# A four-stage order of the attention units, and the cell phase written out, in a one-core transformer and recurrent-cell kernel

**Profiler page.** One profiled execution on the slowest core, in us unless ns is written; L12 is line 12 of the kernel. 1 busy time (PEld: TensorE's weight loads), 2 busy tenths in 40 slices (PEclk: granted clock), 3 DMA queues, 4 the chain that ended last, 5 costly groups with the idle time before them and its releaser, 6 DMA issues.

```text
span 2209.6 us, 97293 instructions
## 1 busy us (share of the span) xinstructions
PE 2097.1 (95%) x43488; PEld 1360.0 (62%) x43621; DVE 1617.6 (73%) x2715; ACT 957.1 (43%) x1608; POOL 1206.5 (55%) x1337
## 2 busy tenths in 40 slices
PE   4899999999999999999999999999999899999997
PEld 2566666666666666666666666666666654545553
DVE  4888888888888888888888888888888422424333
ACT  1455555555455554545555554545455211111100
POOL 3776676767766676767767677666777200000000
PEclk9999999999999999999999999999999759999868
DMA  3001011010110001110111100110100000000000
GB/s 103 32 23 41 32 61 51 32 41 23 69 51 32 32 32 61 47 46 23 41 56 45 42 32 37 55 51 32 41 32 32 31 1 1 5 1 5 0 5 5
DMA packets 22504, 76.39 MB, mean 35 GB/s; under 512 B 3537, under 2 KB 5074, under 8 KB 21842
## 3 DMA queue, kind: packets, MB, share of 16 engines
q1 hardware_dynamic: 22098, 70.30, 8.4%
HBM read 18.91 MB, written 1.05 MB: 9 GB/s over the span
## 4 chain that ended last, share of the span: by engine, by line
PE 89%; DVE 5%; issue 3%; ACT 2%; POOL 1%; SPq 0%; DMA 0%; DVEq 0%; POOLq 0%
PE big L435 25%; PE big L487 14%; PE big L444 8%; PE low L501 8%; PE low L541 7%; PE big L688 7%; PE big L463 7%; PE big L693 4%; PE low L551 3%; PE big L457 2%; ACT gates L859 2%; DVE hist L1115 1%; PE low L516 1%; PE low L510 1%; DVE new_part L1113 1%
## 5 line engine op out<-in xcount | busy, mean ns | idle before, releaser
L435 PE MATMUL big<-wqkv_s,x 128*128 128x512 f32 x1152 | 567.7, 623 | 13.9 <-issue 7.6
L328 POOL TENSOR_TENSOR rot<-rot 128x1024 f32<-128x1024 f32 x192 | 453.2, 2360 | 197.2 <-DVE rot L962 197.2
L347 POOL TENSOR_TENSOR rot<-rot,rn 128x1024 f32<-128x1024 f32 x192 | 365.2, 1902 | 11.3
L487 PEld LDWEIGHTS big<-v,probT 32*32 32x32 f32 x24576 | 269.8, 104 | 144.1 <-issue 140.1
L487 PE MATMUL big<-v,probT 32*32 32x64 f32 x24576 | 337.5, 223 | 16.5 <-issue 11.9
L435 PEld LDWEIGHTS big<-wqkv_s,x 128*128 128x128 f32 x1152 | 202.9, 192 | 203.8 <-issue 176.2
L961 DVE TENSOR_TENSOR rot<-big,tab 128x1024 f32<-128x1024 f32 x192 | 231.9, 1208 | 89.9 <-ACT sq L756 83.3
L756 ACT ACTIVATE sq<-big 128x1024 f32<-128x1024 f32 x192 | 196.3, 1022 | 224.1 <-PE big L435 224.1
L1112 DVE SCALAR_TENSOR_TENSOR kept_part<-gates,hist 128x8 f32<-128x8 f32 x256 | 42.9, 168 | 276.7 <-ACT gates L859 270.2
L688 PEld LDWEIGHTS big<-hist,cellh 128*128 128x128 f32 x1024 | 159.1, 215 | 134.8 <-DVE hist L1115 127.5
L353 POOL TENSOR_TENSOR prob<-prob,rs 128x1024 f32<-128x1024 f32 x96 | 182.6, 1902 | 104.4 <-DVE rs L990 104.3
(11 more groups left out here) (121 smaller groups left out, 2726.7 us busy)
## 6 DMA issues: line engine op xcount, KB each, us to landing
kT<-kT SPq DMA_DIRECT2D x48, 512.0 KB, 3.0
v<-v SPq DMA_DIRECT2D x48, 512.0 KB, 2.9
wqkv_s<-wk SPq DMA_DIRECT2D x6, 512.0 KB, 4.5
wqkv_s<-wq SPq DMA_DIRECT2D x6, 512.0 KB, 3.5
wqkv_s<-wv SPq DMA_DIRECT2D x6, 512.0 KB, 3.5
wo_s<-wo SPq DMA_DIRECT2D x6, 512.0 KB, 3.5
w_s<-w SPq DMA_DIRECT2D x6, 341.0 KB, 3.4
w_s<-w SPq DMA_DIRECT2D x6, 192.0 KB, 2.6
```

The lines of the kernel that those rows point to most:

```text
L328: pool.tensor_tensor(rot[:, buf, :], rot[:, buf, :], rot2[:, buf, :], ALU.add).then_inc(s["add_" + name], 1)
L347: pool.tensor_tensor(kv_order(rot[:, buf, :]), kv_order(rot[:, buf, :]), rn[:, t, :].unsqueeze(2).broadcast_to([P, HEADS, DH]), ALU.mult). ...
L435: mm = pe.matmul(big[:, slot, 512 * half:512 * half + 512], x[:, g, 2 * c + w].rearrange("p b i -> p (b i)"), wqkv_s[:, INNER * k + 512 * ...
L487: mm = pe.matmul(big[32 * row:32 * row + 32, slot, 256 * b + 64 * q:256 * b + 64 * q + 64], probT[32 * b:32 * b + 32, w, h % 2, h // 2, ha ...
```

**Starting point.**

| what | value |
|---|---|
| time, median of 3 runs | 2219.48 us (2210.3 to 2220.15) |
| profiled execution, its own time | 2211.61 us |
| its span | 2209.6 us |
| TensorE busy | 2097.1 us (95%) |
| VectorE busy | 1617.6 us (73%) |
| GpSimd busy | 1206.5 us (55%) |
| ScalarE busy | 957.1 us (43%) |
| 1000 to 1700 us: TensorE, VectorE, GpSimd busy, granted clock | 692.10, 601.17, 497.42 us, 0.99 |
| 1720 to 1760 us: granted clock by 10 us | 0.66, 0.83, 0.66, 0.83 |
| 1780 to 1820 us: granted clock | 0.50 |
| 1820 to 1830 us; 1830 to 1980 us | 0.73; 1.00 |
| 1980 to 1990, 1990 to 2000 us | 0.79, 0.70 |
| 2080 to 2090; 2090 to 2130; 2130 to 2140 us | 0.74; 0.50; 0.87 |

**Computes.**

```python
for i in range(6):                                  # 16 heads of 64, windows of 32
    q, k, v = split(shift_tokens(x) @ Wqkv[i])
    q, k = rotary(l2norm(q) * qs), rotary(l2norm(k) * ks)
    x = local_attention(q, k, v) @ Wo[i] + x        # each window and the one before it
    a, gate = split(layernorm(shift_tokens(x)) @ W1[i] + b1)
    x = (a * gelu(gate)) @ W2[i] + b2 + x
...
def step(h, xt):                                    # 256 steps, one after the other
    m = concat([xt, h]) @ weight + bias
    g, c = sigmoid(m[:, :128] + 1), tanh(m[:, 128:])
    return g * h + (1 - g) * c
out = x + quantised(ys) @ quantised(weight).T + bias
```

**Modification.** The loop gets a fourth stage z: a keeps the projections of K and Q, b has V, the scores and the turned Q1 and K1, t has `attend`, z the output projection and the feed-forward part. Quarters of `attend` and of `scores` come in pairs, with dense products between the pairs. The floor of the squared norm moves from a second VectorE reduction to a Relu on ScalarE and an addition on GpSimd. The last iteration has warming products. The cell phase is written out in 256 steps without loops; its states go into the space of `sq`, with no copy at the end of a chunk; its bias is a product of a 128x128 diagonal matrix with ones (before: one row); bias and input products are four pieces in four steps that take the place of two warming products each.

```diff
-            return [u if 0 <= u < N else None for u in (i, i - 1, i - 2)]
+            return [u if 0 <= u < N else None for u in (i, i - 1, i - 2, i - 3)]
...
+            def warm(n):
+                for _ in range(n):
+                    pe.matmul(big[:, 1, 512:1024], id_b[:], mask[:, 0].rearrange("p h j -> p (h j)"),
+                              start=True, stop=True)
...
+            for i in range(N + 3):
+                a, b, t, z = stages(i)
...
+                    project("V0", 2, b)
+                    scores(0, 0, 0, b)
+                    scores(0, 0, 1, b)
...
+                    project("K0", 1, a)
+                    project_out(z)
...
+                    turn("K1", 2, b)
...
+                    project("Q0", 0, a)
...
+                    attend(0, 2, 0, 0, t)
+                    attend(0, 2, 0, 1, t)
+                    centre(z)
...
+                    turn("Q1", 1, b)
+                    variance(z)
...
+                    attend(0, 2, 1, 0, t)
+                    attend(0, 2, 1, 1, t)
...
+                    project("K1", 1, a)
...
+                    project("V1", 0, b)
+                    widen(0, z)
...
+                    turn("K0", 2, a)
...
+                    scores(1, 0, 0, b)
+                    scores(1, 0, 1, b)
+                    widen(2, z)
+                    widen(1, z)
...
+                    attend(1, 2, 0, 0, t)
+                    attend(1, 2, 0, 1, t)
...
+                    project("Q1", 1, a)
+                    attend(1, 2, 1, 0, t)
+                    attend(1, 2, 1, 1, t)
...
+                    turn("Q0", 0, a)
+                    narrow(z)
...
+            def input_bias(blk, half):
+                out = big[:, 0, 512 * blk:512 * blk + 512].rearrange("p (t q b) -> p t q b", q=2, b=B)[:, :, half, :]
+                pe.matmul(out, cell_diag[:, D * half:D * half + D], ones[:].rearrange("p (t b) -> p t b", b=B),
+                          start=(half == 0), stop=False, skip_group_check=True)
...
-            cell_steps(0, None)
-            with pe.Fori(1, NC) as k:
-                cell_steps(k, k - 1)
+            for n in range(T):
+                k, t = n // CH, n % CH
...
+                if t in (4, 6, 8, 10):
+                    input_piece(k, 1, (t - 4) // 2)
+                    warmers -= 2
+                if t in (40, 42, 44, 46) and k + 1 < NC:
+                    input_piece(k + 1, 0, (t - 40) // 2)
+                    warmers -= 2
...
+                warm(warmers)
...
-                dve.tensor_reduce(ss[:, t, :], ss_floor[:, t], AX.X, ALU.max).then_inc(s["ssc_" + name], 1)
```

More of the change, by code:

```diff
@@ L117, in build @@
         ss = sb("ss", [P, 4, HEADS])
-        ss_floor = sb("ss_floor", [P, 4, HEADS, 2])
+        ssf = sb("ssf", [P, 4, HEADS])
+        floor = sb("floor", [P, HEADS])
+        over = sb("over", [P, 4, HEADS])
         three_halves = sb("three_halves", [P, HEADS])
@@ L270, in more @@
                 return u is not None and u + 1 < N and UNITS[u + 1][0] != UNITS[u][0]
-            for i in range(N + 2):
-                a, b, t = stages(i)
+            for i in range(N + 3):
+                a, b, t, z = stages(i)
+                if more(z):
+                    sp.wait_ge(s["mm_Y"], after(z))
+                    load_wo(UNITS[z + 1][0])
+                if more(a):
+                    sp.wait_ge(s["mm_K1"], after(a))
+                    load_part(UNITS[a + 1][0], 1, "K")
+                if more(b):
+                    sp.wait_ge(s["mm_V1"], after(b))
+                    load_part(UNITS[b + 1][0], 2, "V")
+                if b is not None:
+                    sp.wait_ge(s["mm_S1"], after(b))
+                    sp.dma_start(kT[UNITS[b][2]][:, 0], kT[UNITS[b][2]][:, 2]).then_inc(k_kept[UNITS[b][2]], 16)
+                if more(z):
+                    sp.wait_ge(s["mm_H1"], after(z))
+                    load_w1(UNITS[z + 1][0])
+                if more(a):
+                    sp.wait_ge(s["mm_Q1"], after(a))
+                    load_part(UNITS[a + 1][0], 0, "Q")
                 if t is not None:
@@ L276, in _ @@
                     sp.dma_start(v[UNITS[t][2]][:, 0, :], v[UNITS[t][2]][:, 2, :]).then_inc(v_kept[UNITS[t][2]], 16)
[L277 to L297, removed]
+                if more(z):
+                    sp.wait_ge(s["mm_Z"], after(z))
+                    load_w2(UNITS[z + 1][0])
+            for k in range(NC):
                 sp.wait_ge(fin_ready, k + 1)
-                sp.dma_start(outT[:, bass.ds(k * (CH * B), CH * B)], fin[:]).then_inc(stored, 16)
-            sp.wait_ge(stored, 16 * (NC + 1))
+                sp.dma_start(outT[:, k * (CH * B):(k + 1) * (CH * B)], fin[:]).then_inc(stored, 16)
+            sp.wait_ge(stored, 16 * NC)
         @block.gpsimd
@@ L333, in newton @@
                 t = ORDER.index(name)
+                pool.wait_ge(s["over_" + name], after(u))
+                pool.tensor_tensor(ssf[:, t, :], over[:, t, :], floor[:], ALU.add).then_inc(s["n0_" + name], 1)
                 pool.wait_ge(s["ex_" + name], after(u))
                 pool.tensor_tensor(rr[:, t, :], r0[:, t, :], r0[:, t, :], ALU.mult).then_inc(s["n1_" + name], 1)
+                pool.wait_ge(s["n0_" + name], after(u))
                 pool.wait_ge(s["n1_" + name], after(u))
-                pool.tensor_tensor(rr[:, t, :], rr[:, t, :], ss[:, t, :], ALU.mult).then_inc(s["n2_" + name], 1)
+                pool.tensor_tensor(rr[:, t, :], rr[:, t, :], ssf[:, t, :], ALU.mult).then_inc(s["n2_" + name], 1)
                 pool.wait_ge(s["n2_" + name], after(u))
@@ L399, in _ @@
                     scale("Q0", a)
+                    if a % NG == NG - 1 and a + 1 < N:
+                        make_tables(a + 1)
+                    add("K1", a)
+                    newton("K1", a)
+                    scale("K1", a)
+                if b is not None:
+                    normalise(0, b)
+                if a is not None:
+                    newton("Q1", a)
+                    add("Q1", a)
                 if b is not None:
@@ L402, in _ @@
                 if a is not None:
[L403 to L409, removed]
                     scale("Q1", a)
-                if t is not None and UNITS[t][0] == L - 1:
-                    finish(t)
+                if z is not None and UNITS[z][0] == L - 1:
+                    finish(z)
         @block.tensor
@@ L558, in _ @@
             pe.wait_ge(ready, 2)
-            for i in range(N + 2):
-                a, b, t = stages(i)
+            for i in range(N + 3):
+                a, b, t, z = stages(i)
+                if b is not None:
+                    pe.wait_ge(s["oT1"], after(b - 2))
+                    pe.wait_ge(s["cp_K0"], after(b))
+                    project("V0", 2, b)
+                    scores(0, 0, 0, b)
+                    scores(0, 0, 1, b)
                 if a is not None:
@@ L563, in _ @@
                         pe.wait_ge(s["x_ready"], after(a - UPL))
[L564 to L567, removed]
+                    pe.wait_ge(s["sq_Q1"], after(a - 1))
+                    pe.wait_ge(s["rope_Q1"], after(a - 1))
+                    project("K0", 1, a)
+                if z is not None:
+                    project_out(z)
+                if i == N + 2:
+                    pe.wait_ge(s["cp_Q1"], after(N - 1))
+                    warm(3)
+                if b is not None:
+                    pe.wait_ge(s["cp_V0"], after(b))
+                    turn("K1", 2, b)
                 if a is not None:
                     pe.wait_ge(s["sub0"], after(a - 1))
[L570 to L573, removed]
+                    project("Q0", 0, a)
                 if t is not None:
-                    project_out(t)
+                    if b is not None:
+                        pe.wait_ge(s["cp_K1"], after(b))
+                    else:
+                        pe.wait_ge(s["oT1"], after(t - 1))
+                    attend(0, 2, 0, 0, t)
+                    attend(0, 2, 0, 1, t)
+                if z is not None:
+                    centre(z)
+                    if starts(z):
+                        biases(z)
+                if i == N + 2:
+                    warm(2)
                 if b is not None:
@@ L596, in _ @@
-                if b is not None:
-                    pe.wait_ge(s["sub1"], after(b))
-                    attend(0, 2, 0, 0, b)
-                if t is not None:
[L600 to L608, removed]
+                        pe.wait_ge(s["sq_Q1"], after(b))
@@ new lines, in _ @@
+                        pe.wait_ge(s["rope_Q1"], after(b))
+                    turn("Q1", 1, b)
+                if z is not None:
+                    variance(z)
+                if i == N + 2:
+                    warm(3)
+                if t is not None:
+                    attend(0, 2, 1, 0, t)
+                    attend(0, 2, 1, 1, t)
+                if a is not None:
+                    if b is not None:
```

(201 more changed lines are left out.)

220 lines of the change are left out of this document (62 added, 158 removed), and 2 rows, old and new, of the table names.

**Effect.** Run time went down by 2.8%.

The kernel after takes 2148.39 us (median of 4 runs, 2143.19 to 2151.3) beside 2216.52 us for the kernel before on the same chip: ratio 0.9722, 95% interval 0.968 to 0.9765.

A forecast was written before the change was run, and what follows sets the result against it. TensorE was taken to set the time of the unit loop to about 1,720 us, a chain that of the cell phase. Sum: 2219 - 50 (cell) - 20 (turns) + 5 (fourth stage) = 2154, say 2155 us, range 2115 to 2190.

The forecast's parts named there:

- 50 us less in the cell: Cell phase up to the last step: from 411 us to 256 x 1.36 = 348 plus about 13.
- the clock holds because the idle loop ends go: Cell phase: idle loop ends precede the clock falls; without them 30 us come back from some 100 us of low stretches.
- the heavy steps: Cell steps with input products and bias, 3.39 and 3.06 us in one pair, should lose little in pieces replacing warming products.
- a step would stay at 1.36 us: Cell phase: each of 256 steps takes 1.36 us at full clock, against 1.94 us where the clock is halved.
- The term for the units: Unit loop: six turns from dense to small tiles instead of twelve save 29 us over 48 units, 20 counted.
- the price of a turn: Unit loop, TensorE: a turn from dense to small tiles costs 0.10 us, from 1.92 against 1.82 us start to start.
- The term for the extra stage: Unit loop: one more iteration of filling and draining, set against a fuller end with warming products, loses 5 us.
- The warming products meant to soften the end: End of the unit loop: a fuller end with warming products stands against the fourth stage's filling and draining; net 5 us lost.
- the strongest way to be slower: Every unit: TensorE waits 1.5 us for VectorE or GpSimd, clock falling after; 2225 us or more; chance of slower 0.05.

**Why the prediction was right, and where its parts were not.**

The forecast of 2155 us came from three terms: 50 us less in the cell, 20 less from fewer turns between dense and small tiles, 5 more for the fourth stage, together 65 us less. The kernel took 2148.39 us, 2.8% less than before. The two traces differ by 63.8 us, 45.7 in the cell and 18.0 ahead of it. That the sum came so near is in part luck: the cell gave 4 us less than its term, the units 14 more, the fourth stage cost 11 more, and these misses cancel.

The main cause is the new cell phase, on a held clock and with no overlong steps: from the first Tanh to the last it went from 413.7 to 368.0 us. The new cell behind the old units took 368.4 us and by itself gave a ratio of 0.9838 (0.9783 to 0.9892), where the whole change gave 0.9722.

Three things the forecast said of the cell.

- That the clock holds because the idle loop ends go. This was its weak step, though the clock did hold. In the kernel before, a chunk's end has 2.83 us of "issue" in the chain of waits, and the next step's products take 1.02 us instead of 0.62; with the loops written out and nothing else changed these falls are gone, but the kernel took as long as before (ratio 1.001, 0.9974 to 1.0047). The forecast left the bias out. With the bias as a product of one row in the otherwise new cell the clock fell to half within 3 us of such a product, and did so at all seven places that the cell has for bias products; the phase took 409.8 us and the kernel 2192.53 us (ratio to before 0.9866 instead of 0.9722). The full diagonal, as long at full clock (0.68 us against 0.69), kept it at 1.00 at all of them, in four traces (one fall, of some 4 us, stood elsewhere). With three warming products put back beside the one-row product it fell at three of the seven, and the phase took 389.1 us. So the diagonal is what the moved pieces need: some 42 us of this phase hang on it. In the kernel before, the longest low stretch, some 50 us to about 1824 us, also began with a one-row product, but behind 3.16 us of idle time; which of the two set it off no run shows. The Trainium skill's "TensorE: Matmul & The Clock Gate", in "What's actually happening", has the clock set by how busy the engine has been. The trace agrees with that only in part: in the ten us in which the clock fell behind the one-row product TensorE was busy for 9.46.
- That the heavy steps (bias, input product and three warming products in one step) would lose little once cut into pieces. That held. In the cell with the loops only written out the sixteen heavy steps take 2.68 to 3.13 us each, from Tanh to Tanh, 21.4 us more than sixteen steps of 1.43 us; in the new cell the steps with a piece take 1.43 to 1.52 us, but for one of 1.76. That is most of the 26.6 us between these two phases (394.6 and 368.0). No run has the heavy steps with the diagonal, so the pieces are not parted from it by a run of their own. (The forecast's 3.39 and 3.06 us for one pair of heavy steps are read from starts in the chain of waits that cuts their products; from Tanh to Tanh the pair takes 3.12 and 2.68 us.)
- That a step would stay at 1.36 us. It became 1.43, which over the 192 steps that had been in a loop is 13 us. The kernel before shows it too: its first chunk, which was already written out, has steps of 1.43 us, and the chunks in the loop 1.36. In the written-out steps a wait of VectorE's sequencer stands as an instruction of its own between Tanh and the first VectorE operation. The forecast took its step from the loop.

The term for the units was right in kind and too low in size. The forecast took 0.10 us as the price of a turn, by how much longer a dense run keeps TensorE ahead of small tiles than ahead of transposes, and counted nothing for the way back: two runs of 64 small products take 1.56 us in the kernel before (0.78 each), one of 128 takes 1.40 in the kernel after. With TensorE alone a fresh round with two quarters in one run took 3.33 us and the same work with the quarters apart 3.68, 0.35 less for a joining; over twelve rounds only 0.07 us each was left, and in a second pass nothing. In the whole kernel the busy time per unit, with six joinings, fell by 1.62 us (35.01 to 33.39), of which 0.84 us came back as idle time, most of it "issue" in the middle of runs of small tiles. A unit takes 34.63 instead of 35.41 us, 34 us over 44 units. The Trainium skill's "TensorEngine Tiling (Array Packing)", in "Key Properties", says that a change of tiling mode drains the engine; the 3.33 and 3.68 us fit that, and no run here shows the drain itself.

Neither half of the unit change does this alone. Joining the quarters in the three-stage order left the units at 35.78 us and the kernel at a ratio of 1.0058: TensorE's busy time fell to 33.9 us, its idle time rose to 1.9. The four-stage order with the quarters apart took 36.72 us a unit, ratio 1.0224. That the four-stage order loses less because its dense products lie between the runs of small tiles is argued from the two timelines, not shown by a run of its own.

The term for the extra stage was too small: the filling and draining cost 16 us (34 less from the units, 18.0 less in all ahead of the cell), not 5. The warming products meant to soften the end gave nothing: without them the kernel took 2144.9 us and the cell again 368.1.

The waits for VectorE or GpSimd feared as the strongest way to be slower, 1.5 us a unit, did not come: TensorE's idle time per unit grew by 0.84 us to 1.25, less than what its busy time lost, and the profile lays most of it to no engine.

**What to carry to other kernels.**

In this cell the clock fell behind bias products of one row and not behind full ones of the same length: adding a bias as a diagonal of the full size cost no more time (0.68 us against 0.69) and held the clock. Look at where the granted clock falls and at the product just before. Do not credit a change with a shorter phase in one trace before the timed runs agree: the written-out loops shortened theirs by 19 us, and the runs were no faster. Joining small-tile products took busy time off TensorE in both orders (35.0 to 33.9 and 33.4 us a unit), but only in one of them did the units get shorter, so read idle time beside busy time.

**What was not expected of the hardware.**

- A one-row product of 0.69 us was followed within 3 us by half the clock (0.61 to 0.88 us for the same step products), though the engine's busy share in that stretch was 9.46 of 10 us.
- Runs of small tiles, repeated with only dense products between, got slower with nothing else at work: 1.41 us, then over 1.6 us for 128 instructions, with idle times of up to 0.46 us in mid-run, and once 2.02 us ahead of a dense product, that no engine released. What they wait for is open.
- Written-out cell steps are slower than the same steps in a loop, 1.43 against 1.36 us, in one and the same trace.
